# The last row tile of an output layer, cut at column 384 instead of 256

## The diff under test

The cut between the two parts moves from column 256 to column 384: the first part has 384 columns, the second 128. Matmuls, squares, multiplications by gamma, final products and stores follow, through `last_halves` and the two stores. Their number and order stay as they are.

```diff
-        last_halves = [(psA[:, KT - 1, :E // 2], slice(0, E // 2)), (psB[:, LAST_BANK[0], E // 2:], slice(E // 2, E))]
+        LAST_CUT = 3 * P
+        last_halves = [(psA[:, KT - 1, :LAST_CUT], slice(0, LAST_CUT)),
+                       (psB[:, LAST_BANK[0], LAST_CUT:], slice(LAST_CUT, E))]
...
             sp.wait_ge(last_half, 2)
-            sp.dma_start(out_v[TILES - 1, KT - 1][:, E // 2:], res[:, KT - 1, E // 2:]).then_inc(stored, 16)
+            sp.dma_start(out_v[TILES - 1, KT - 1][:, LAST_CUT:], res[:, KT - 1, LAST_CUT:]).then_inc(stored, 16)
...
                 act.wait_ge(last_half, 1)
-                act.dma_start(out_v[n, KT - 1][:, :E // 2], res[:, KT - 1, :E // 2]).then_inc(stored, 16)
+                act.dma_start(out_v[n, KT - 1][:, :LAST_CUT], res[:, KT - 1, :LAST_CUT]).then_inc(stored, 16)
```

## The program it belongs to

```python
x = x + _L0_cond_ref(x, itok, weight, bias)        # linear layer chosen by subject
...
soma = gelu(einsum('btc,ec->bte', x, Wsoma) + bsoma)
out = einsum('btc,ec->bte', soma * gate, Wout)
mu = out.mean(-1, keepdims=True)
var = out.var(-1, keepdims=True)
return (out - mu) / sqrt(var + 1e-05) * gamma + beta   # added to x
```

## Where the time went without the edit

| | before |
|---|---|
| median of 3 runs | 561.41 us |
| profiled execution, its own time | 561.03 us |
| its span in the trace | 558.9 us |
| PE busy | 553.1 us (99%) |
| VectorE busy | 490.2 us (88%) |
| ScalarE busy | 227.8 us (41%) |
| granted TensorE clock, mean | 0.999 of full speed |
| first matmul of the last row tile starts | 551.34 us |
| last square starts | 554.40 us |
| last store is issued | 556.78 us |

### Profiler output for the unedited kernel

How to read it: one execution, slowest core, us unless ns; L and a number is a source line. 1 busy time by engine, 2 the same in 40 slices (tenths; PEclk the granted TensorE clock), 3 DMA queues, 4 the chain that set the end, 5 groups by cost and what they waited for, 6 DMA issues and landing times.

```text
span 558.9 us, 7063 instructions
## 1 busy us (share of the span) xinstructions
PE 553.1 (99%) x2452; PEld 458.2 (82%) x2452; DVE 490.2 (88%) x746; ACT 227.8 (41%) x383; POOL 76.8 (14%) x101
## 2 busy tenths in 40 slices
PE   9999999999999999999999999999999999999996
PEld 8888888888788888888888888888888888888885
DVE  6799999898998988899898997979979799799966
ACT  6886544213533145341454116341172421633241
POOL 0000024100250004200052000520005100061002
PEclk9999999999999999999999999999999999999999
DMA  7733120413003300243002230031400311005102
GB/s 258 262 135 83 38 76 0 147 24 95 0 35 117 112 1 0 75 150 85 29 1 76 76 113 1 1 113 38 113 0 0 114 38 39 0 1 151 39 0 75
DMA packets 32634, 37.86 MB, mean 68 GB/s; under 512 B 2770, under 2 KB 19666, under 8 KB 32610
## 3 DMA queue, kind: packets, MB, share of 16 engines
q1 hardware_dynamic: 32178, 37.14, 21.9%
q10 hardware_dynamic: 432, 0.41, 0.2%
HBM read 20.73 MB, written 8.42 MB: 52 GB/s over the span
## 4 chain that ended last, share of the span: by engine, by line
PE 76%; DVE 15%; issue 4%; ACT 3%; DMA 1%; DVEq 0%; SPq 0%; POOLq 0%; ACTq 0%; POOL 0%
PE psA L326 10%; PE psA L325 10%; PE psA L324 10%; PE psB L326 9%; PE psB L324 9%; PE psB L325 9%; PE psA L500 4%; PE psA L501 4%; PE psA L504 4%; DVE tr L1032 3%; DVE tr L1090 2%; DVE cts L955 2%; DVE tr L952 1%; DVE th L952 1%; DVE wg L955 1%
## 5 line engine op out<-in xcount | busy, mean ns | idle before, releaser
L912 POOL TENSOR_TENSOR res<-res,beta_b 128x512 f32<-128x512 f32 x28 | 51.3, 1863 | 385.0 <-DVE xs_sgs L955 385.0
L1090 DVE TENSOR_TENSOR_SCAN tr<-decay,tr_last,tr 128x512 f32<-128x512 f32 x64 | 78.6, 1270 | 0.0
L711 ACT ACTIVATE cts<-tr 128x512 fp32r<-128x512 f32 x32 | 20.3, 633 | 93.8 <-DVE tr L1097 93.6
L955 DVE TENSOR_TENSOR cts<-tr,cts 128x512 fp32r<-128x512 f32 x64 | 50.7, 793 | 5.6 <-ACT cts L711 5.6
L1032 DVE TENSOR_TENSOR_SCAN tr<-decay,ctx_last,y 128x512 f32<-128x512 f32 x32 | 53.4, 1710 | 0.0
L736 ACT ACTIVATE th<-psA,half_b 128x512 f32<-128x512 f32 x24 | 16.5, 689 | 80.8 <-PE psA L326 80.8
L952 DVE SCALAR_TENSOR_TENSOR tr<-th,blend,mod 128x512 f32<-128x512 f32 x64 | 45.3, 749 | 1.1
L324 PE MATMUL psB<-xs_sgs,wl 128*128 128x512 f32 x116 | 45.1, 389 | 0.0
L325 PE MATMUL psB<-xs_sgs,wl 128*128 128x512 f32 x116 | 45.1, 389 | 0.0
L326 PE MATMUL psB<-xs_sgs,wl 128*128 128x512 f32 x116 | 45.1, 389 | 0.0
L670 ACT ACTIVATE cts<-tr 128x512 fp32r<-128x512 f32 x32 | 20.2, 633 | 59.5 <-DVE tr L1032 59.4
(11 more groups left out here) (211 smaller groups left out, 1287.5 us busy)
## 6 DMA issues: line engine op xcount, KB each, us to landing
res<-normed SPq DMA_DIRECT2D x64, 128.0 KB, 2.7
out<-res SPq DMA_DIRECT2D x31, 256.0 KB, 2.0
xraw<-in_x_t SPq DMA_DIRECT2D x7, 1024.0 KB, 5.5
mod<-mod_rows SPq DMA_DIRECT2D x8, 512.0 KB, 3.7
res<-in_w_g SPq DMA_DIRECT2D x4, 256.0 KB, 4.7
res<-in_w_temp SPq DMA_DIRECT2D x4, 256.0 KB, 4.7
xraw<-in_w_out SPq DMA_DIRECT2D x4, 256.0 KB, 3.5
xraw<-in_w_subj SPq DMA_DIRECT2D x1, 1024.0 KB, 5.4
```

The source lines that it names most:

```text
L711: act.activation(cts[:, tr_slot(c), HI], tr0[:, c % 2], ACT.Copy).then_inc(bl_hi, 1)
L912: pool.tensor_tensor(res[:, j], res[:, j], beta_b[:], ALU.add).then_inc(res_beta, 1)
L955: return dve.tensor_tensor(dst, a, bits(hi), ALU.subtract)
L1090: dve.tensor_tensor_scan(buf, decay[:, 1 + d:2 + d].to_broadcast([P, N]), buf, tr_last[:, d, c:c + 1], ALU.mult, ALU.add).then_inc(trace, 1)
```

## Forecast, written ahead of the run

The last row tile's serial chain was taken to show every added cost in full: products +0.66 and +1.44 (TensorE 2.1 us later), square -0.15, store -0.1 to -0.2, net about +1.8 us; 563.1 us predicted, range 561.1 to 563.6.

## Measured

Run time stayed within half a per cent, up by 0.16%.

The changed kernel takes 562.25 us (median of 22 runs, 561.51 to 563.0) against 561.38 us for the kernel before, timed beside it (also 22 runs). The ratio is 1.0016, 95% interval 1.001 to 1.0022: slower by about 0.9 us, with 0.56 to 1.24 us inside the interval. The time lies in the predicted range, but at half the predicted loss.

A forecast was written before the change was run, and what follows sets the result against it.

The forecast's parts named there:

- The wide products: First part of the last tile, TensorE: twelve 384-column products at about 0.175 us take 2.1 us instead of 1.44, 0.66 more.
- The narrow products: Second part of the last tile, TensorE: twelve 128-column products at 0.24 us take 2.9 us against 1.44, 1.44 more.
- a second reason: Last tile, TensorE: each product brings a weight load lasting 192 ns, longer than a narrow product could cover.
- The strongest rival: Last tile: F32R keeps its rate at 128 columns, loads stay hidden, TensorE ends unchanged; 561.2 us, no chance of its own.
- The shorter square: Second part's sum of squares on ScalarE: 128 columns instead of 256 save about 0.15 us of 0.48 in the chain.
- The store: Last store at the kernel's end: carries half the bytes, giving back perhaps 0.1 to 0.2 us.

## Afterwards

### Why the loss was half of the forecast

**Main cause.** The change costs time because its 128-column products are too short to cover the weight load that each of them brings. In these traces a load of 128x128 weights follows the one before no faster than every 0.11 us; the stream of 128 columns needs 0.06. With 256 columns (0.12 us) the load stayed just hidden; with 128 it shows. So the 12 products of the second part take 1.31 us (554.44 to 555.75 in the chain) where the stream alone would need about 0.7 (12 x 0.06). The first part grew from 1.43 to 2.10 us, and the second gave back only 0.14 (from 1.45 to 1.31): all 24 products of the tile take 3.41 us instead of 2.88, +0.53 us at the end of a serial chain, where nothing hides it. Halving the weight columns of the narrow products (half of their output rows left out) brought their spacing to 0.06 us and the time back to 561.19 us, that of the kernel before; splitting the 128 columns into two groups of 64 left the spacing at 0.11 us and so added 1.32 us in the trace.

The Trainium skill, "TensorE: Matmul & The Clock Gate", section "LDWEIGHTS (loading the stationary operand)", puts a weight load at its columns divided by 1.2, in ns, and says that its rows do not count. For 128 columns that is an estimate of 107 ns. The trace agrees: 0.11 us between starts with 128 weight columns, at 128 and at 64 moving columns; no run here varied the rows. The same page of the Trainium skill, section "Back-to-back issue gap", gives about 81 ns for a matmul of 128 columns in a sustained stream; these F32R products took 0.11 us, and here the measurement decides.

**The wide products: right.** The prediction read 0.175 us for 384 columns off the prices of 256 and 512. They took 0.175 (2.10 us for twelve).

**The narrow products: right that they give little back, wrong in price and sign.** This is the step that failed. The prediction took the price of a 128-column product from the warm-ups at the kernel's start, plain f32 matmuls that need two records each, and got 2 x 0.12 = 0.24 us. An F32R product is one record with one weight load, and it measured 0.11, so the second part took 1.31 us and not 2.9: 0.14 us less than before, where 1.44 more was forecast. Nor was 0.12 us read from the warm-ups: their 24 records start between 1.1 and 5.4 us, 0.19 us apart on average. The prediction also doubted that F32R products keep their rate per column below 256 columns. That doubt was unfounded: with a load that is ready a 128-column product takes 0.06 us and one of 64 takes 0.03, in proportion to the columns. The load was named as a second reason, but read by the length of its record, 192 ns. Part of a record overlaps with its neighbours. Even the kernel before refuted 192 ns as a price: its loads had records of the same length and followed each other every 0.12 us (timeline before, weight loads alone):

```profile
551.81 0.19 PEld L326 LDWEIGHTS psA<-wout,xs_sgs 128*128 128x128 f32 x1
551.93 0.19 PEld L324 LDWEIGHTS psA<-wout,xs_sgs 128*128 128x128 f32 x1
```

The strongest rival, that F32R keeps its rate and the loads stay hidden, was right in its first half and wrong in its second.

**The shorter square: right in kind, smaller.** 0.15 us were expected back, from one record of 256 columns and one of 512 that belongs to another function; a square took 383 ns at 256 columns and 277 at 128. The two ScalarE records in the chain went from 0.48 to 0.38 us, and the stretch from the last product to the first final product from 1.49 to 1.38.

**The store: wrong sign.** Half the bytes in the last store were to give back 0.1 to 0.2 us, a figure for which the prediction named no row. With only the final products and the two stores cut at 384, the stretch from the first final product to the end of the span grew by 0.2 us (3.03 to 3.23); in the changed kernel by 0.14. The final products still sum to 0.88 us. What changed is that the last store is issued 0.26 us after the first (557.78 and 558.04) instead of 0.39, behind 192 KB instead of 128, and lands 1.9 us after its issue instead of 1.7. Whether it waits there or whether rows of 512 bytes cost more was not tried. By the runs alone this part (561.63 us, ratio 0.9995 to 1.0013) is not told from nothing.

**The sum.** Forecast: +2.1 for the products, -0.15, -0.1 to -0.2, so +1.8 us (563.2 from 561.41; 563.1 was stated). The trace: +0.53 - 0.11 + 0.14 = +0.56 us. The runs say +0.87 us, with 0.56 to 1.24 inside the interval; the trace lies at its lower edge. What separates the two medians beyond 0.56 us stays open. In the profiles the stretch before the last tile by itself varied: its first product started between 551.50 and 552.49 us in the six kernels profiled here (the two of the diff and four variants of them), which do the same work up to that point. The warm-ups account for most of that: they took 4.62 us in the earliest, 5.08 in the next and 5.49 in the other four. What made them differ is not shown; the granted clock reads 1.00 there in all six.

The time lies in the range (561.1 to 563.6 us), but that range spanned the forecast and the rival's 561.2 us alike, so lying inside it says little for the price taken; the forecast of 563.1 us was 0.85 us too high. A ratio within 0.2% had been given 0.42, a loss of more than 0.2% the larger 0.56.

### What to carry to other kernels

In these traces a matmul with its own weights cost the longer of its stream and the load of the next weights, so look for the number of moving columns at which the two meet: here 0.11 us of load against 0.12 us of stream at 256 columns. Where a tile is cut to shorten a serial end, a part narrower than that saves little behind TensorE (0.1 us in a square) and pays for it in every product (0.05 us, eleven times). Read the price of a pipelined instruction from the distance between starts, not from the length of its record.

### What was not expected of the hardware

A weight load's record lasts 0.19 us at 128 weight columns and 0.14 at 64: the difference, about 0.05 us for 64 columns, fits the 0.11 us between starts, and the rest of the record overlaps with the next.

GpSimd's first small addition took 190 ns in the kernel before (553.77 us in its timeline) and 439 ns after the change, with the same 128x1 operands. After the change it lies beside a final product of 512 columns on VectorE (554.78 to 555.53 us, the addition from 555.14); before, it began as such a product ended (553.79 us). All four kernels whose products are cut at 384 show 0.44 us, beside such a product, and the two whose products are cut at 256 show 0.19. That fits, but whether the product is the cause was not tried; before and after the change the addition was off the chain. The second addition took 190 ns in the kernel after too. The first, in its groups by form:

```profile
L943 POOL TENSOR_TENSOR squares_eps<-squares,eps 128x1 f32<-128x1 f32 x1 | 0.4, 439 | 0.5 <-ACT soma L842 0.5
```
